# New places for all steps of the second stage in the list that the engines walk, and another order of waits

**Profiler page.** How to read it: one execution, slowest core, us unless ns; L and a number is a source line. 1 busy time by engine, 2 the same in 40 slices (tenths; PEclk the granted TensorE clock), 3 DMA queues, 4 the chain that set the end, 5 groups by cost and what they waited for, 6 DMA issues and landing times.

```text
span 625.7 us, 13718 instructions
## 1 busy us (share of the span) xinstructions
PE 598.9 (96%) x4724; PEld 391.7 (63%) x4724; DVE 482.1 (77%) x1797; ACT 403.1 (64%) x690; POOL 316.7 (51%) x382
## 2 busy tenths in 40 slices
PE   7999998999999999999999999999999999999895
PEld 3576644445456676666666666666666656667785
DVE  2857879868678888977999798889888988853555
ACT  3564737455557686777677767686777666775653
POOL 7140252412333666455837474557555665665763
PEclk9999979589779998999999999999999999999998
DMA  8701004202400240034003400340133000000000
GB/s 301 252 3 35 1 3 158 47 3 103 104 2 2 104 104 1 2 121 104 4 2 120 104 1 3 136 89 1 46 117 63 3 19 3 3 3 18 1 18 18
DMA packets 25271, 34.69 MB, mean 55 GB/s; under 512 B 7849, under 2 KB 14450, under 8 KB 24946
## 3 DMA queue, kind: packets, MB, share of 16 engines
q1 hardware_dynamic: 24450, 33.80, 18.7%
q10 hardware_dynamic: 752, 0.01, 0.1%
HBM read 20.17 MB, written 13.11 MB: 53 GB/s over the span
## 4 chain that ended last, share of the span: by engine, by line
PE 73%; DVE 11%; ACT 3%; issue 3%; SPq 1%; POOL 1%; DMA 0%; DVEq 0%; ACTq 0%; POOLq 0%
PE turn L1197 18%; PE turn L1189 14%; PE psV L1253 11%; PE psS L1223 7%; PE psW L1241 7%; DVE psS L1475 4%; PE turn L1159 3%; PE turn L1139 2%; PE turn L1082 2%; PE turn L1170 1%; PE turn L1074 1%; DVE late L1540 1%; PE turn L1181 1%; PE turn L1142 1%; PE turn L1126 1%
## 5 line engine op out<-in xcount | busy, mean ns | idle before, releaser
L1475 DVE CUSTOM_DVE_ANT_0 psS<-psS,maskb 128x128 f32<-128x128 f32 (+1 forms) x498 | 232.1, 517 | 43.0 <-PE psS L1223 41.4
L1382 ACT ACTIVATE prob<-psW 128x1024 f32<-128x1024 f32 (+1 forms) x192 | 182.7, 952 | 79.3 <-PE psW L1241 78.7
L1036 POOL TENSOR_SCALAR_AFFINE_SELECT prob<-prob 128x512 f32<-128x512 f32 x128 | 80.1, 635 | 164.1 <-ACT prob L1382 163.3
L1197 PE MATMUL turn<-wexp,late 128*128 128x128 f32 x1016 | 129.9, 282 | 1.9 <-DVE late L1540 1.3
L1197 PEld LDWEIGHTS turn<-wexp,late 128*128 128x128 f32 x1016 | 119.8, 193 | 12.3 <-issue 6.3
L1540 DVE SCALAR_TENSOR_TENSOR late<-late,turn 128x512 f32<-128x512 f32 x128 | 87.0, 682 | 40.5 <-ACT late L1339 38.0
L1223 PE MATMUL psS<-kT,qT 24*128 24x256 f32 (+1 forms) x498 | 110.8, 415 | 5.5 <-DVE top L1475 3.7
L1339 ACT ACTIVATE late<-turn 128x512 f32<-128x512 f32 x128 | 76.5, 600 | 41.2 <-PE turn L1189 37.7
L1241 PE MATMUL psW<-qT,kT 26*128 26x256 f32 (+2 forms) x512 | 97.0, 411 | 3.3 <-ACT prob L1382 2.6
L1253 PE MATMUL psV<-prob,va 128*32 128x512 f32 (+3 forms) x1024 | 93.8, 463 | 0.0
L1051 POOL TENSOR_TENSOR late<-late 128x512 f32<-128x512 f32 x62 | 79.1, 1276 | 4.9
(11 more groups left out here) (283 smaller groups left out, 776.7 us busy)
## 6 DMA issues: line engine op xcount, KB each, us to landing
kT<-stackk SPq DMA_DIRECT2D x28, 192.0 KB
qT<-stackq SPq DMA_DIRECT2D x28, 192.0 KB
qT<-shiftT SPq DMA_DIRECT2D x256, 2.0 KB
stackk<-ks SPq DMA_DIRECT2D x7, 512.0 KB, 3.2
stackq<-qs SPq DMA_DIRECT2D x7, 512.0 KB, 4.2
prob<-in_xT SPq DMA_DIRECT2D x4, 512.0 KB, 6.4
X<-in_x SPq DMA_DIRECT2D x1, 2048.0 KB, 15.9
out<-late SPq DMA_DIRECT2D x8, 256.0 KB, 2.4
```

The lines of the kernel that those rows point to most:

```text
L1036: pool.affine_select(out=blk, in_=blk, compare_op=ALU.is_ge, fill=0.0, base=0, pattern=[[0, 4], [1, P]], channel_multiplier=-1).then_inc(s ...
L1197: last = mm(into[:, D * c:D * c + D], hid[:, n % 2, k, P * c:P * c + P], wexp2[:, n, k, :], start=(k == 0), stop=(k == 1))
L1382: A(into, src, ACT.Exp).then_inc(s["exp_ready"], 1)
L1475: last = V.tensor_tensor_reduce(at, at, maskb[:, T - P * (c + 1):T], 1.0, BIG, ALU.add, ALU.max, top[:, u % 2, c, 2 * p + j:2 * p + j + 1])
```

**Timings so far.**

- median of 3 runs: 628.9 us (627.12 to 630.53)
- span of the profiled execution: 625.7 us
- TensorE busy: 598.9 us (96%)
- VectorE busy: 482.1 us (77%)
- ScalarE busy: 403.1 us (64%)
- GpSimd busy: 316.7 us (51%)
- TensorE's share of the chain that ended last: 73%
- VectorE's share of it: 11%

**Computes.**

```python
# first layer: gated attention (gate is 0 but for the 32 best tokens of a batch)
q, k, v = split(x @ w_qkv.T)
dots = einsum('bhid,bhjd->bhij', q, k) * SCALE * (gate[:, None, :, None] * gate[:, None, None, :])
x = layernorm(x + (softmax(dots) @ v) @ w_out.T + b_out)

# second layer
h = rmsnorm(x, g1)
q, c = h @ Wq, h @ Wdkv
k, v = c @ Wuk, c @ Wuv
y = x + (softmax(where(causal, q @ k.T / sqrt(8), -1e9)) @ v) @ Wo
t = rmsnorm(y, g2)
top_v, top_i = top_k(t @ gate_w, 2)                  # 8 experts
hid = silu(einsum('td,edh->teh', t, w1))             # 256 hidden
moe = einsum('te,ted->td', combine(softmax(top_v), top_i), einsum('teh,ehd->ted', hid, w2))
x = layernorm(x + y + moe)                           # y + moe is the layer, x its residual
```

**Patch.** Nearly every number in the tables of places is another one, so most steps stand elsewhere in the list; their kinds and counts are the same, but for 51 unread products where there were 57. In the last batch the residuals on GpSimd stand behind the root and the scale, where they stood ahead of both (in the other batches they stood behind already). The six row additions stand at places -20.1 to 3.2, where they stood at -3.5 to 1.2. Some steps of TensorE wait for their operand first and for their bank last, where the bank came first (`OWN_WAIT_FIRST`); waits of "attnT" and "down" for several steps name the latest first; the waits of "hidden" and "sum" on ScalarE and of "add" on GpSimd change places. ScalarE's wait for the values product ahead of an exponential is gone: the new assertion holds that product ahead of the weight step in TensorE's order.

The tables of the units, gates, sums, adds, selects, values, maxima and the first two batches are left out here.

```diff
--- before.py
+++ after.py
@@ -608,154 +608,166 @@
 
 AHEAD = 10
 WEIGHT_AT = [
-    0.021, -0.023, 0.172, 0.091, 0.147, 0.116,
+    0.231, 0.602, 0.481, 0.52, -0.229, 0.249,
 ]
 
 SCORE_AT = [
-    0.235, 0.285, 0.164, 0.086, 0.012, 0.113,
+    0.391, 0.471, -0.196, 0.27, 0.152, 0.069,
 ]
 
...
 LEAD = 3
...
 LAST_LEAD = 4
 
...
-TURN_PITCH = 2.707
+TURN_PITCH = 3.345
 
 OF_BATCH = {
-    ("next", 0): -37.083, ("nextT", 0): -30.746, ("raw", 0): -29.843, ("raw", 1): -29.646, ("raw", 2): -27.291,
-    ("store", 0): -25.063, ("stack", 0): -21.697, ("turn", 0): 8.238, ("turn", 1): 14.32, ("turn", 2): 23.497,
-    ("turn", 3): 26.693, ("attnT", 0): 29.735, ("project", 0): 30.414, ("statistics", 0): 30.971,
-    ("moments", 0): 31.338, ("root", 0): 31.533, ("scale", 0): 34.249, ("residuals", 0): 36.009,
-    ("tokensT", 0): 35.244, ("split", 0): 35.848, ("logits", 0): 36.707, ("rank", 0): 36.557,
-    ("compare", 0): 36.913, ("combine", 0): 40.32, ("norm", 0): 65.35, ("norm root", 0): 65.371,
-    ("result", 0): 67.549,
+    ("next", 0): -37.918, ("nextT", 0): -32.174, ("raw", 0): -30.397, ("raw", 1): -30.331, ("raw", 2): -27.873,
+    ("store", 0): -23.524, ("stack", 0): -16.454, ("turn", 0): 8.943, ("turn", 1): 15.233, ("turn", 2): 23.673,
+    ("turn", 3): 27.199, ("attnT", 0): 28.753, ("project", 0): 30.299, ("statistics", 0): 31.175,
+    ("moments", 0): 30.626, ("root", 0): 29.326, ("scale", 0): 33.853, ("residuals", 0): 41.039,
+    ("tokensT", 0): 34.914, ("split", 0): 36.51, ("logits", 0): 36.625, ("rank", 0): 36.905,
+    ("compare", 0): 37.725, ("combine", 0): 39.596, ("norm", 0): 65.502, ("norm root", 0): 66.077,
+    ("result", 0): 67.767,
 }
 
...
 OF_LAST = {
-    ("turn", 0): 10.821, ("turn", 1): 17.154, ("turn", 2): 21.015, ("turn", 3): 28.513, ("attnT", 0): 29.326,
-    ("project", 0): 30.513, ("statistics", 0): 32.251, ("moments", 0): 30.364, ("root", 0): 32.532,
-    ("scale", 0): 34.31, ("residuals", 0): 30.741, ("tokensT", 0): 34.497, ("split", 0): 36.325,
-    ("logits", 0): 37.26, ("rank", 0): 36.738, ("compare", 0): 37.68, ("combine", 0): 42.469,
-    ("norm", 0): 66.806, ("norm root", 0): 67.18, ("result", 0): 69.603,
+    ("turn", 0): 12.006, ("turn", 1): 17.34, ("turn", 2): 21.516, ("turn", 3): 27.576, ("attnT", 0): 28.884,
+    ("project", 0): 30.402, ("statistics", 0): 31.026, ("moments", 0): 31.949, ("root", 0): 31.226,
+    ("scale", 0): 31.353, ("residuals", 0): 40.959, ("tokensT", 0): 35.283, ("split", 0): 34.723,
+    ("logits", 0): 37.565, ("rank", 0): 37.468, ("compare", 0): 38.812, ("combine", 0): 42.826,
+    ("norm", 0): 91.213, ("norm root", 0): 91.815, ("result", 0): 100.431,
 }
 
...
 EARLY = {
-    0: -42.398, 1: -23.345,
+    0: -75.615, 1: -12.931,
 }
 
 NORMALIZE_EARLY = {
-    0: 6.396, 1: -6.248,
+    0: -0.156, 1: -4.077,
 }
 
 NORMAL_FROM = {
-    2: 2.748, 3: 11.969, 4: 22.954, 5: 51.019, 6: 57.813, 7: 92.278,
+    2: 2.652, 3: 11.728, 4: 22.897, 5: 50.392, 6: 57.696, 7: 93.511,
 }
 
 OTHER_HALF = {
-    ("half parts", 0): -40.794, ("half parts", 1): -39.97, ("half parts", 2): -9.955, ("half parts", 3): -5.597,
-    ("half parts", 4): -5.202, ("half parts", 5): -0.694, ("half scores", 0): 6.765, ("half scores", 1): 6.972,
-    ("half exponentials", 0): 8.856, ("half sums", 0): 9.148, ("half weights", 0): 9.401,
-    ("half turned", 0): 11.034, ("half turned", 1): 16.617, ("half outputs", 0): 17.956,
-    ("half outputs", 1): 19.634, ("half delta", 0): 20.321,
+    ("half parts", 0): -49.485, ("half parts", 1): -45.166, ("half parts", 2): 0.227, ("half parts", 3): -7.164,
+    ("half parts", 4): -1.195, ("half parts", 5): -4.298, ("half scores", 0): 4.885, ("half scores", 1): 6.604,
+    ("half exponentials", 0): 8.508, ("half sums", 0): 9.294, ("half weights", 0): 12.217,
+    ("half turned", 0): 13.305, ("half turned", 1): 14.849, ("half outputs", 0): 17.566,
+    ("half outputs", 1): 18.712, ("half delta", 0): 20.889,
 }
 
 UNREAD_AT = [
-    -33.991, -32.16, -28.904, -19.356, -7.869, -7.51, 0.169, 3.334, 0.778, 0.967, 1.503, 8.507, 15.245, 16.842,
-    25.465, 26.856, 28.658, 35.691, 38.732, 38.748, 11.859, -1.985, 11.472, 14.597, 10.877, 59.509, 7.139,
-    9.369, 34.613, 26.457, 6.105, 0.338, -36.215, -4.344, -4.464, -4.162, 44.483, 31.13, -35.771, 3.143, 35.189,
-    59.962, 23.707, 32.019, 59.749, 28.671, 36.811, 1.384, 15.083, 23.228, 24.305, -16.8, -37.496, 3.42, 12.547,
-    3.368, -19.129,
+    16.242, 9.045, -2.883, 30.926, -39.224, 27.82, -6.957, -27.013, -1.589, -26.103, -1.645, -40.395, -40.936,
+    -21.163, 34.608, -5.275, 28.341, 27.35, 29.372, -6.393, 11.092, 23.924, -41.65, 9.249, 14.526, -42.753,
+    28.953, -37.977, -33.184, 10.527, 14.286, 1.432, -10.468, 8.926, 6.4, 7.629, -10.188, 35.763, 35.634, 9.724,
+    15.603, 10.172, 26.621, 23.762, 27.096, -4.829, -6.286, 24.934, 11.977, -20.793, 23.548,
 ]
 
-OFFSET_EARLY = -6.602
-
-
-ROWS_FROM = -3.474
-
-ROWS_PITCH = 0.935
+OFFSET_EARLY = -3.635
+
+
+ROWS_FROM = -20.051
+
+ROWS_PITCH = 4.641
 
 IN_TURN = ("rest", "apply", "half parts", "half scores", "half outputs", "half delta", "turn", "attnT", "project", "tokensT", "logits", "keys", "queries", "nextT", "qkv", "raw",
            "hidden", "down")
 BANKS = 3
+OWN_WAIT_FIRST = ("turn", "attnT", "project", "tokensT", "logits", "nextT", "down")
+
+
+def values_lead_weights():
+
+    for i, (kcs, _) in enumerate(WEIGHTS):
+        for kc in kcs:
+            assert VALUE_AT[kc] < WEIGHT_STEPS + i + WEIGHT_AT[i]
+
+
+values_lead_weights()
+
 
 def expert_units(lead):
 
@@ -1036,16 +1048,15 @@
                     pool.affine_select(out=blk, in_=blk, compare_op=ALU.is_ge, fill=0.0, base=0,
                                        pattern=[[0, 4], [1, P]], channel_multiplier=-1).then_inc(s["masked"], 1)
                 elif what == "add" and (b < B - 1 or n < NE - 2):
+                    wait_free(pool, "down", b, n)
                     if n == 0:
+                        pool.wait_ge(s["comb_ready"], b + 1)
                         pool.wait_ge(s["both_ready"], b + 1)
                     else:
                         pool.wait_ge(s["prod_used"], NE * b + n)
                     if n == NE - 1 and b + 2 < B:
 
                         pool.wait_ge(s["shift_ready"], NG * (b + 3))
-                    wait_free(pool, "down", b, n)
-                    if n == 0:
-                        pool.wait_ge(s["comb_ready"], b + 1)
                     own(pool.tensor_tensor(prod[:, n % 2, :, :], prod[:, n % 2, :, :],
                                            comb[:, :, n:n + 1].broadcast_to([P, C, D]), ALU.mult))
                     pool.tensor_tensor(acc[:, b % 2, :, :], acc[:, b % 2, :, :], prod[:, n % 2, :, :],
@@ -1058,12 +1069,17 @@
         def _(pe):
             mm, tr = nc.tensor.matmul, nc.tensor.transpose
 
+            def bank_is_left(step):
+
+                if bank_of[step][1]:
+                    pe.wait_ge(is_free(*step), bank_of[step][1])
+
             for place, step in enumerate(order):
                 what, b, n = step
                 if what in IN_TURN:
                     into = bank(*step)
-                    if bank_of[step][1]:
-                        pe.wait_ge(is_free(*step), bank_of[step][1])
+                    if what not in OWN_WAIT_FIRST:
+                        bank_is_left(step)
 
                 if what == "apply":
                     i, a = divmod(b, HB)
@@ -1155,28 +1172,33 @@
                 elif what == "turn":
 
                     pe.wait_ge(s["oT_sb"], NG * b + n + 1)
+                    bank_is_left(step)
                     for c in range(C):
                         last = tr(into[:, P * c:P * c + P], oT[:, n, P * c:P * c + P], ident[:, :])
                     last.then_inc(is_full(*step), 1)
                 elif what == "attnT":
-                    for g in range(NG):
+                    for g in reversed(range(NG)):
                         wait_free(pe, "turn", b, g)
+                    bank_is_left(step)
                     for c in range(C):
                         last = tr(into[:, P * c:P * c + P], attn[:, c, :], ident[:, :])
                     last.then_inc(is_full(*step), 1)
                 elif what == "project":
                     wait_free(pe, "attnT", b, 0)
+                    bank_is_left(step)
                     for c in range(C):
                         last = mm(into[:, D * c:D * c + D], attnT[:, P * c:P * c + P], wo[:, :], start=True,
                                   stop=True)
                     last.then_inc(is_full(*step), 1)
                 elif what == "tokensT":
                     pe.wait_ge(s["t_ready"], b + 1)
+                    bank_is_left(step)
                     for c in range(C):
                         last = tr(into[:, P * c:P * c + P], t[:, c, :], ident[:, :])
                     last.then_inc(is_full(*step), 1)
                 elif what == "logits":
                     wait_free(pe, "tokensT", b, 0)
+                    bank_is_left(step)
```

(78 more changed lines are left out.)

**Forecast.** The prediction took TensorE to set the time from about 200 us on, with missing clock before that. It summed 4 (clock), 1 (fillers), 0.5 (end) and some 0.5 (steady batches) to 6 us: 622.9 us, between 612 and 633.

**After the run.** The edit cost 0.96% of the run time.

| | before | after |
|---|---|---|
| median, 4 runs each | 628.99 us | 634.13 us (632.55 to 638.63) |
| ratio after / before | | 1.0096 (95% interval 1.005 to 1.0142) |
| span of the profiled execution | 625.7 us | 636.8 us |
| TensorE busy | 598.9 us | 605.8 us |
| VectorE busy | 482.1 us | 485.0 us |

The change made the kernel about 1% slower, where 622.9 us had been forecast. The interval of the ratio lies above 1, but the difference is within the 2% that count as the same time. The profiled execution of after is the longest of its four (638.63 us), so its trace shows more loss (11 us) than the medians do (5 us). An execution over 1.5% above the fastest of its kernel counts as slow, and the ratios leave it out.

What follows compares the result with a forecast made beforehand.

Steps and rivals of the forecast that it cites:

- the steady batches move by at most 1 us: From about 200 us on: TensorE sets the time and no product is removed, so no more than 1 us in all.
- the idle half microsecond: TensorE's idle time in a steady 60 us stretch; the reordered waits can return only part, some 0.5 us counted.
- the 21.6 us of missing clock at the start: Missing clock shares over 80 to 130 and 160 to 200 us; halved stretches move and shrink, returning 4 us.
- Six unread products fewer: Filler products whose result nobody reads fall from 57 to 51: 2.3 us at most, counted as 1.
- The later residuals: Last batch: residuals on GpSimd follow the scale; their 1.28 us in the chain stands beside ScalarE's squares, so worth little.
- the end 0.5 us: TensorE's 1.1 us idle ahead of the last token transposes, of which 0.5 us is counted as gained.
- The slower side that was named: Fewer and moved fillers leave pauses that halve the clock for another stretch, costing 11.4 us: 634 us, chance of slower 0.20.

Runs made afterwards that it cites:

- another run of the same steady order: Changed kernel with one number changed, the sixth score step of each group at 0.6 instead of 0.069: 636.55 us, ratio 1.0144 (1.0087 to 1.02).

**Why the prediction was wrong.**

The main cause: in the changed order TensorE comes to score products of the steady batches before VectorE has taken the maxima (`top`) of the score step ahead, and so it waits, and the two heads of a step run one after the other instead of side by side. In four steady batches at full clock this order took 247.7 us where the old one took 240.2; of the 7.5 us, 4.4 are more busy time of TensorE for the same products (237.6 to 242.1) and 3.1 are more idle time (2.6 to 5.7). The end of the kernel won 2.8 us, which leaves 4.7; the medians are 5.1 us apart. With maxima over 32 columns instead of up to 512 the changed order took 231.6 us and the old one 233.0, and the whole kernels 593.05 and 601.83 us (605.15 with one longer execution): without VectorE's delay the changed order is the faster one. The maxima cost the old order 7.2 us per four batches and the changed one 16.1; the difference of 8.9 is the loss of 7.5, and the gain of 1.4 that it hides. Short maxima relieve VectorE in all it does; that it is the score products which lost by them is seen in TensorE's rows: they covered 4.3 us less in the old order with short maxima (51.6 to 47.3) and 9.7 less in the changed one (57.7 to 48.0), and TensorE's idle time fell by 2.1 us (2.6 to 0.5) and 5.6 us (5.7 to 0.1).

**TensorE sets the time, it is busy for 59.55 of 60 us, so the steady batches move by at most 1 us.** This is the step that failed: they lost 7.5 us in four batches. A busy share near 100% was read as a floor. But the score products use 24 rows of the array each, and those of different heads and of the transposed scores run at the same time in different rows. Busy time counts such products once when they overlap and twice when they don't: 256 score products of 400 ns cover 51.6 us in the old order and 57.7 in the new one. So TensorE stayed 98% busy and yet did less per microsecond. Two things could have told this ahead: VectorE was busy for 53.5 of the same 60 us, and the old trace already had TensorE's weight loads waiting 21.6 us for `top`:

```profile
PEld psS L1223 <- DVE top L1475: 21.6, 54, 1.1
```

The Trainium skill says on the page "TensorEngine Tiling (Array Packing)", in Key Properties, that different tiles of the array can load weights and multiply in parallel; this trace agrees, with two products of 0.44 us each that take 0.44 us together. And the page "Perfetto Trace Analysis", in "Identifying the Most-Contended Engine", calls the matmul busy share no good measure of how close a kernel is to its limit, as pipelined instructions look smaller. This case agrees that the share misleads, though by products that no longer run side by side: the same products of four batches were busy for 237.6 and for 242.1 us, a share of 99% and 98%.

**Which part of the change does it.** With only three numbers of the change in the kernel before (in each group of four heads the third score step 0.36 of a slot earlier, with its maximum and a step of the transposed scores; a group has six slots), the kernel took 637.27 us, ratio 1.012 (1.0035 to 1.0205), and the four batches 246.6 us at full clock. Moving that step early is thus enough for a loss of this size. The traces tie it to the work between this step and the one ahead: in the old order 12 of 16 groups have an expert product there and take 0.48 us for the step, the other four 1.02 us; in the changed order no group has one, and the mean is 0.96 us. The early step isn't shown to be the one culprit within the changed kernel: putting the three numbers back there gave 638.91 us and steady batches of 247.8 us, no better than 247.7. The expert units stand elsewhere, only four of the 16 groups got one between the two score steps, and TensorE waited 2.1 us for exponentials. The sixth score step is long as well (0.75 us, 0.54 before). No repair of the changed order was found.

**The new order of waits returns at most a fraction of the idle half microsecond.** Right for the steady batches: with only the waits changed they took 239.9 us. The whole kernel took 627.22 us, ratio 0.9954 (0.9921 to 0.9988); where this half per cent comes from isn't settled, and only 0.3 us of it are in those batches.

**A fifth of the 21.6 us of missing clock at the start comes back, 4 us.** Wrong. Up to 230 us, which is about the start of the third batch's values in both, the mean granted clock is 0.90 in both profiled runs, and that point is reached at 229.4 us before and 230.8 us after. The halved stretches moved, as the prediction said, and didn't shrink; the row additions spread over 23 slots and the new places of the other half's gate returned nothing that the trace shows.

**Six unread products fewer are 1 us.** Their number fell to 51, and 6 of 380 ns are 2.3 us of TensorE's time; no run isolated them, and nothing was won up to the third batch.

**The later residuals are worth little, the end 0.5 us.** The first half held: GpSimd's sum for the root still starts right behind ScalarE's last square (0.08 us), so the 1.28 us of the residuals had been covered. TensorE's wait ahead of the last token transposes fell from 1.1 to 0.6 us, as counted. The end as a whole gained more: from the copy of the last batch's last values product to the end it took 50.8 us instead of 53.6, with TensorE idle for 7.1 us instead of 9.5. With only the waits changed it took 53.3 us, so the places win it; which of them isn't shown. It was the one gain of the change, and the steady loss is larger.

**The slower side that was named.** The prediction gave 0.20 to slower and put it at 634 us, by more pauses at the start that halve the clock. The time came out at 634.13 us, but for another reason, and that the two figures agree is chance. Some clock was lost besides, in the steady batches: two stretches of 3.4 us at half clock in the profiled run, worth 3.2 us, and none in another run of the same steady order. They are an extra of single runs, not the cause.

**What to carry to other kernels.**

A TensorE that is busy for 99% of a stretch is no floor where its products are small tiles that can run side by side: look at how much time a group covers against count times duration, and at what its weight loads wait for. When products and the engine that empties their bank take turns, the distance between two products in the list must leave room for the emptying, so ask of every moved product what stands between it and the one ahead. Places found together are hard to exchange in parts: with the early step, with all scores, maxima and weights, or with all tables of the steady batches put back as before, the changed kernel took 638.91, 671.52 and 712.69 us, none better than either whole set. A quick test for such a coupling is to make the emptying short in both kernels and to see whether the difference goes.

**What the runs showed of the hardware.**

Two score products of 384 columns in different rows took 0.44 us together; when the second had to wait, the pair took 0.96 us. Products of unchanged length (398 to 400 ns) thus filled between 47.3 and 57.7 us for the same 256 of them.

The same steady order had the TensorE clock halved (1.2 for 2.4 GHz) twice for 3.4 us in one run and never in another. In the 5 us in which one of these began TensorE had been busy for 4.47 of 5 us, after 5.00 us in the stretch ahead; the clock fell within the last quarter of a microsecond of it and stayed down into the next. Both halvings began at the third score step of a group or right behind it, where TensorE had just idled for 0.33 us and about 0.2 us ahead of its two heads; the run without halvings has the same waits:

```profile
370.00:375.00 5.00, 5.00 (x54) 3.68 (x48) 4.86 (x21) 3.01 (x6) 4.54 (x6) 1.00 0.00 0
375.00:380.00 5.00, 4.47 (x30) 2.48 (x28) 4.83 (x26) 3.75 (x6) 3.19 (x4) 0.99 0.02 4
380.00:385.00 5.00, 5.00 (x28) 4.32 (x28) 1.76 (x7) 1.00 (x2) 0.00 (x0) 0.67 0.02 4
```
